# Eight-row loads for part of two tiles, a wider form of the first half's layers, and matmuls ahead of the third unit

### What is the reference?

```python
w = jnp.einsum('bf,of->bo', wfts, ft_w) + ft_b      # wfts, bfts: 1024 x 5120; ft_w: 4 x 5120
b = jnp.einsum('bf,of->bo', bfts, ft_w) + ft_b
acc = stm * jnp.concatenate([w, b], axis=1) + (1.0 - stm) * jnp.concatenate([b, w], axis=1)
l1_x = jnp.clip(acc, 0.0, 1.0)
l2_x = jnp.clip(jnp.einsum('bi,oi->bo', l1_x, l1_w) + l1_b, 0.0, 1.0)      # l1_w: 8 x 8
return jnp.einsum('bi,oi->bo', l2_x, l2_w) + l2_b                          # 1024 x 1
```

### Which lines change?

For tiles 0 and 1 of wfts the last 256 of the 5120 features are left out of the large loads. They come in 32 loads of eight rows (every fourth row): rows 0 to 63 to their own place, rows 64 to 127 to partitions 0 to 63 of a new buffer `moved`. Their own place for the upper rows is set to zero. VectorE turns the parts apart, and TensorE adds the product of `moved` with eight matmuls. Ahead of unit 3, once five of its tiles are turned, TensorE runs 32 matmuls in a loop, into a PSUM tile that is written anew later. The layers of the first 512 rows use 128 columns on 32 partitions (one matmul for each step) instead of 32 columns on four groups of partitions; their copies, clips and the store follow that layout.

```diff
+LOW, LOW_STEP, LOW_T = 8, 4, 2
+LOW_BLOCKS = 8
+LOW_FIRST = BLOCKS - LOW_BLOCKS
+HALF_P = P // 2
+LOW_STARTS = [q * Q + r for q in range(HALF_P // Q) for r in range(LOW_STEP)]
...
+WARM, WARM_T = 16, 5
...
+        moved = sb("moved", [HALF_P, LOW_T, LOW_BLOCKS * Q])
...
-                part = slice(half * HALF_F, (half + 1) * HALF_F)
+                part = slice(half * HALF_F, HALF_F if half == 0 else LOW_FIRST * Q)
                 sp.dma_start(rows[0][:, 0, part], feats[0][:, 0, part]).then_inc(first_loaded[half], 16)
             for t in range(1, TILES):
-                sp.dma_start(rows[t // HALF_T][:, t % HALF_T], feats[0][:, t]).then_inc(row_loaded[t - 1], 16)
+                part = slice(0, (LOW_FIRST if t < LOW_T else BLOCKS) * Q)
+                sp.dma_start(rows[t // HALF_T][:, t % HALF_T, part],
+                             feats[0][:, t, part]).then_inc(row_loaded[t - 1], 16)
+                if t == LOW_T - 1:
+                    for low_t in range(LOW_T):
+                        for p in LOW_STARTS:
+                            own = slice(p, p + (LOW - 1) * LOW_STEP + 1, LOW_STEP)
+                            other = slice(HALF_P + p, HALF_P + p + (LOW - 1) * LOW_STEP + 1, LOW_STEP)
+                            sp.dma_start(rows[0][own, low_t, low_part],
+                                         feats[0][own, low_t, low_part]).then_inc(low_loaded, 16)
+                            sp.dma_start(moved[own, low_t], feats[0][other, low_t, low_part]).then_inc(low_loaded, 16)
...
+            nc.gpsimd.memset(rows[0][HALF_P:P, 0:LOW_T, low_part], 0.0).then_inc(upper_zeroed, 1)
             nc.gpsimd.memset(one_row[:], 1.0).then_inc(row_set, 1)
 
             nc.gpsimd.memset(part_row[:], 1.0 / NQ).then_inc(row_set, 1)
+            pool.wait_ge(upper_zeroed, 1)
...
-                    part = rows[t // HALF_T][:, t % HALF_T, half * HALF_F:(half + 1) * HALF_F]
+                    end = LOW_FIRST * Q if t < LOW_T and half == 1 else (half + 1) * HALF_F
+                    part = rows[t // HALF_T][:, t % HALF_T, half * HALF_F:end]
                     nc.vector.transpose(part, part).then_inc(rows_turned, 1)
+                if t == LOW_T - 1:
+                    dve.wait_ge(low_loaded, 2 * 16 * len(LOW_STARTS) * LOW_T)
+                    for low_t in range(LOW_T):
+                        part = rows[0][0:HALF_P, low_t, low_part]
+                        nc.vector.transpose(part, part).then_inc(low_turned, 1)
+                    part = moved[:].rearrange("p t f -> p (t f)")
+                    nc.vector.transpose(part, part).then_inc(low_turned, 1)
             for t in range(TILES):
...
+            def multiply_moved():
+                weights = w_diag[0:HALF_P].rearrange("p b q s o -> p (b q s o)")
+                for b in range(LOW_FIRST, BLOCKS):
+                    j = b % NQ
+                    nc.tensor.matmul(acc[0][j * Q:(j + 1) * Q, 0:LOW_T * Q],
+                                     weights[:, b * Q - Q // 2:b * Q + Q // 2],
+                                     moved[:, :, (b - LOW_FIRST) * Q:(b - LOW_FIRST + 1) * Q], start=False, stop=False)
...
+                if group == 0:
+                    pe.wait_ge(upper_zeroed, 1)
+                    pe.wait_ge(low_turned, LOW_T + 1)
+                    multiply_moved()
                 pe.wait_ge(rows_turned, (group + 1) * TILES)
                 multiply_rows(group, 1).then_inc(unit_done, 1)
+
+
+            pe.wait_ge(tiles_turned, WARM_T)
+            with pe.Fori(0, WARM):
+                for j in range(2):
+                    nc.tensor.matmul(p_y[1][j * Q:(j + 1) * Q, 0:WARM_T * Q],
+                                     w_diag[:, j].rearrange("p q s o -> p (q s o)"),
+                                     raw[0][:, 0:WARM_T, j * Q:(j + 1) * Q], start=True, stop=True)
...
+            def add_groups_first(side):
+                return nc.tensor.matmul(p_x1[0][0:Q, 0:N // 2], cols[:, C_SEL:C_SEL + Q], mixed[side][:, 0:N // 2],
+                                        start=side == 0, stop=side == 1)
+
+            def layer1_first():
+                return nc.tensor.matmul(p_x2[0][0:Q, 0:N // 2], l1_diag[0:Q, 0:NQ].rearrange("p q h -> p (q h)"),
+                                        x1[0][:], start=False, stop=True)
+
+            def layer2_first():
+                return nc.tensor.matmul(p_y[0][0:NQ, 0:N // 2], l2_diag[0:Q, 0:NQ], x2[0][:], start=True, stop=True)
...
```

More of the change, by code:

```diff
@@ L115, in evaluate @@
         b_sums = sb("b_sums", [P, N // 2])
[L116 to L121, removed]
+        x1_raw = sb("x1_raw", [Q, N // 2])
+        x2_raw = sb("x2_raw", [Q, N // 2])
+        y_raw = sb("y_raw", [NQ, N // 2])
+        x1 = [sb("x1_0", [Q, N // 2]), sb("x1_1", [P, GN])]
+        x2 = [sb("x2_0", [Q, N // 2]), sb("x2_1", [P, GN])]
+        y_out = [sb("y_out0", [NQ, N // 2]), sb("y_out1", [PAIRS, GN])]
         acc = [ps(f"acc{s}", [P, 512]) for s in range(SIDES)]
@@ L132, in evaluate @@
         first_loaded = [sem(f"first_loaded{half}") for half in range(2)]
+        low_loaded = sem("low_loaded")
+        upper_zeroed = sem("upper_zeroed")
+        low_turned = sem("low_turned")
         row_loaded = [sem(f"row_loaded{t}") for t in range(1, TILES)]
@@ L181, in evaluate @@
         halves = out.rearrange("(h b r) o -> h b (r o)", h=2, r=Q)
+        first_out = out.rearrange("(h t q r) o -> h q t (r o)", h=2, q=NQ, r=Q)[0]
         rows = [x[:].rearrange("p (t h) f -> p t (h f)", h=2) for x in raw]
         eye = small[:, S_EYE:S_EYE + Q]
+        low_part = slice(LOW_FIRST * Q, BLOCKS * Q)
         def repeat(part, times):
@@ L234, in _ @@
             pool.wait_ge(y_first_copied, 1)
-            nc.gpsimd.tensor_scalar(y_out[0][:], y_raw[:], cols[0:PAIRS, C_L2B:C_L2B + 1], None,
+            nc.gpsimd.tensor_scalar(y_out[0][:], y_raw[:], cols[0:NQ, C_L2B:C_L2B + 1], None,
                                     ALU.add).then_inc(y_first_ready, 1)
@@ L257, in _ @@
             act.wait_ge(x1_first_sum, 1)
-            nc.scalar.copy(x1_raw[:], p_x1[0][:, 0:GN]).then_inc(x1_first_copied, 1)
+            nc.scalar.copy(x1_raw[:], p_x1[0][0:Q, 0:N // 2]).then_inc(x1_first_copied, 1)
             act.wait_ge(x2_first_sum, 1)
-            nc.scalar.copy(x2_raw[:], p_x2[0][:, 0:GN]).then_inc(x2_first_copied, 1)
+            nc.scalar.copy(x2_raw[:], p_x2[0][0:Q, 0:N // 2]).then_inc(x2_first_copied, 1)
             act.wait_ge(y_first_sum, 1)
-            nc.scalar.copy(y_raw[:], p_y[0][0:PAIRS, 0:GN]).then_inc(y_first_copied, 1)
+            nc.scalar.copy(y_raw[:], p_y[0][0:NQ, 0:N // 2]).then_inc(y_first_copied, 1)
             act.wait_ge(y_first_ready, 1)
-            act.dma_start(halves[0], y_out[0][:]).then_inc(first_stored, 16)
+            act.dma_start(first_out, y_out[0][:].rearrange("q (t r) -> q t r", r=Q)).then_inc(first_stored, 16)
         @block.vector
@@ L348, in _, with add_l1_bias_first @@
                                  start=True, stop=False)
[L350 to L354, removed]
+            def add_l1_bias_first():
+                nc.tensor.matmul(p_x2[0][0:Q, 0:N // 2], l1b_all[:, 0:NQ].rearrange("k a m -> k (a m)"),
+                                 one_row[:, 0:N // 2], start=True, stop=False)
+            nc.tensor.matmul(p_x2[1][:, 0:GN], l1b_all[:].rearrange("k a m -> k (a m)"), one_row[:, 0:GN],
+                             start=True, stop=False)
             def multiply_rows(group, half):
@@ L385, in _, with add_groups, layer1 @@
             multiply(0, HALF_B // 2, HALF_B // 2).then_inc(unit_done, 1)
-            def add_groups(h, side, start=False, stop=False):
+            def add_groups_first(side):
[6 more added lines that the diff above has]
+                return nc.tensor.matmul(p_y[0][0:NQ, 0:N // 2], l2_diag[0:Q, 0:NQ], x2[0][:], start=True, stop=True)
+            def add_groups(side):
                 for g in range(GROUPS):
-                    t = h * HALF_T + g
-                    last = nc.tensor.matmul(p_x1[h][g * Q:(g + 1) * Q, 0:GN], cols[:, C_SEL:C_SEL + Q],
-                                            mixed[side][:, t * Q:(t + 1) * Q], start=start, stop=stop)
+                    t = HALF_T + g
+                    last = nc.tensor.matmul(p_x1[1][g * Q:(g + 1) * Q, 0:GN], cols[:, C_SEL:C_SEL + Q],
+                                            mixed[side][:, t * Q:(t + 1) * Q], start=side == 0, stop=side == 1)
                 return last
-            def layer1(h):
+            def layer1():
                 for g in range(GROUPS):
@@ L398, in layer1 @@
                     last = nc.tensor.matmul(
-                        p_x2[h][part, 0:GN],
-                        l1_diag[part, g * NQ:(g + 1) * NQ].rearrange("p q h -> p (q h)"), x1[h][part, :],
+                        p_x2[1][part, 0:GN],
+                        l1_diag[part, g * NQ:(g + 1) * NQ].rearrange("p q h -> p (q h)"), x1[1][part, :],
                         start=False, stop=True)
                 return last
```

(20 more changed lines are left out.)

### What did one profiled run look like?

How to read it: one execution, slowest core, us unless ns; L and a number is a source line. 1 busy time by engine, 2 the same in 40 slices (tenths; PEclk the granted TensorE clock), 3 DMA queues, 4 the chain that set the end, 5 groups by cost and what they waited for, 6 DMA issues and landing times.

```text
span 110.4 us, 2556 instructions
## 1 busy us (share of the span) xinstructions
PE 51.7 (47%) x1188; PEld 41.6 (38%) x1188; DVE 93.9 (85%) x65; ACT 13.8 (12%) x18; POOL 7.2 (7%) x12
## 2 busy tenths in 40 slices
PE   0097000000069956000039992500089999949971
PEld 0085000000069945000029992400044556828760
DVE  0269949899898947989899999999999999999921
ACT  4269992000000000000000000100000000000100
POOL 8900000000000000000000000010000000010120
PEclk9999999999999999975555799996555999995898
DMA  4999999999999999999999999999999999999300
GB/s 62 381 427 464 415 423 467 393 445 438 401 460 408 421 460 392 445 438 389 423 419 427 418 427 418 427 414 423 414 410 415 414 407 408 397 391 382 119 7 1
DMA packets 6459, 42.20 MB, mean 382 GB/s; under 512 B 785, under 2 KB 2321, under 8 KB 4145
## 3 DMA queue, kind: packets, MB, share of 16 engines
q1 hardware_dynamic: 6368, 41.95, 92.2%
q10 hardware_dynamic: 80, 0.10, 0.3%
HBM read 42.04 MB, written 0.00 MB: 381 GB/s over the span
## 4 chain that ended last, share of the span: by engine, by line
DMA 55%; PE 19%; DVE 16%; issue 4%; SPq 3%; ACT 0%
DMA raw<-wfts 45%; DVE raw L296 13%; PE acc L359 10%; DMA raw<-bfts 10%; PE acc L369 7%; SPq L202 3%; DVE raw L305 3%; SPq L200 1%; PE p_l1w L351 0%; PE p_x L391 0%; PE p_x L398 0%; DVE mixed L319 0%; ACT b_sums L256 0%; PE p_y L405 0%; PE p_stm L391 0%
## 5 line engine op out<-in xcount | busy, mean ns | idle before, releaser
L305 DVE STREAM_TRANSPOSE raw<-raw 128x2560 f32<-128x2560 f32 x16 | 44.6, 2824 | 6.1 <-DMA raw<-wfts 6.1
L296 DVE STREAM_TRANSPOSE raw<-raw 128x2560 f32<-128x2560 f32 (+6 forms) x36 | 45.2, 1331 | 0.2 <-DMA raw<-bfts 0.2
L359 PE MATMUL acc<-raw,w_diag 128*32 128x128 f32 x640 | 22.2, 307 | 38.6 <-DVE raw L305 34.8
L359 PEld LDWEIGHTS acc<-raw,w_diag 128*32 128x32 f32 x640 | 20.9, 126 | 39.7 <-issue 25.3
L369 PE MATMUL acc<-raw,w_diag 128*32 128x128 f32 (+1 forms) x480 | 23.5, 349 | 11.2 <-DVE raw L296 9.5
L369 PEld LDWEIGHTS acc<-raw,w_diag 128*32 128x32 f32 x480 | 15.3, 122 | 18.8 <-DVE raw L296 10.9
L251 ACT COPY w_diag<-w_cols 32x640 f32<-32x640 f32 x8 | 10.4, 1346 | 1.1 <-DVE w_cols L274 1.0
L254 ACT COPY w_sums<-acc 128x256 f32<-128x256 f32 x1 | 0.4, 372 | 53.7 <-PE acc L359 53.7
L225 POOL TENSOR_TENSOR mixed<-w_sums,mix 128x256 f32<-128x256 f32 x1 | 0.7, 725 | 66.0 <-ACT w_sums L254 66.0
L269 DVE COPY to_all<-small 32x128 f32<-32x128 f32 x1 | 0.7, 690 | 5.0 <-DMA small<-params 5.0
L221 POOL MEMSET w_diag<- 128x5120 f32 x1 | 4.4, 4354 | 0.0
(11 more groups left out here) (46 smaller groups left out, 15.8 us busy)
## 6 DMA issues: line engine op xcount, KB each, us to landing
raw<-wfts SPq DMA_DIRECT2D x7, 2560.0 KB, 31.0
raw<-bfts SPq DMA_DIRECT2D x9, 1280.0 KB, 20.9
raw<-bfts SPq DMA_DIRECT2D x6, 640.0 KB, 14.9
raw<-wfts SPq DMA_DIRECT2D x2, 1280.0 KB, 7.5
raw<-bfts SPq DMA_DIRECT2D x4, 480.0 KB, 17.3
raw<-bfts SPq DMA_DIRECT2D x4, 320.0 KB, 15.0
raw<-bfts SPq DMA_DIRECT2D x4, 240.0 KB, 12.2
raw<-bfts SPq DMA_DIRECT2D x4, 160.0 KB, 9.2
```

The costliest lines, as they stand in the source:

```text
L296: return nc.vector.transpose(part, part)
L305: nc.vector.transpose(part, part).then_inc(rows_turned, 1)
L359: done = nc.tensor.matmul(acc[0][j * Q:(j + 1) * Q, group * HALF_T * Q:(group + 1) * HALF_T * Q], w_diag[:, b].rearrange("p q s o -> p (q ...
```

### What were the times without the change?

| what | before |
|---|---|
| time, median of 3 runs (lowest to highest) | 112.13 us (112.01 to 112.39) |
| time of the profiled execution, and its span | 112.3 us, 110.4 us |
| moved by DMA | 42.20 MB, mean 382 GB/s |
| VectorE busy | 93.9 us (85%) |
| TensorE busy (matmul) | 51.7 us (47%) |
| issue of the seven whole-tile loads of wfts on SyncE | 3.61 us |
| issue of the store of 2 KB on SyncE | 0.36 us |

### What was predicted before the run?

The prediction took the loads as the bound, with VectorE following them and TensorE 1.4 us behind. It summed 112.13 - 0.6 (balance) + 0.2 (extra loads) - 0.4 (layers) - 0.2 (matmuls ahead) = 111.1 us, range 110.3 to 112.3.

### What happened to the run time?

New time over old: 1.097, so slower.

The kernel after takes 122.91 us (122.6 to 123.0, 6 runs); the kernel before, in the same runs, takes 112.0 us. The ratio is 1.097, with a 95% interval of 1.0951 to 1.0989: 10.9 us slower. The span of the profiled execution grows from 110.4 to 121.1 us.

A forecast was written before the change was run, and what follows sets the result against it.

The forecast's parts named there:

- the cost of issuing: Small loads before the third tile: 32 issues at about 0.36 us each, 11.5 us, third tile's load out near 14 us.
- the way to the other side: Strongest contrary case: issues, completions and 1 KB packets cost more than the balance gives, ending at 112.9 us; slower had 0.14.
- what 32 loads cost the engines: DMA engines: 32 more loads, each with its own completion, were given 0.2 us of cost.
- VectorE's extra turns of the split parts: VectorE: two extra turns cost some 0.6 us, but before 54 us, where it waits half a microsecond or more per tile.
- The balance of the engines: First term, end of loads: eight-row loads use the early half of the engines, so the last landing comes 0.6 us earlier.
- The layers of the first 512 rows: Second term, TensorE's unbroken last stretch: twelve fewer matmuls in the sum of groups, six fewer in the first layer, 0.4 us gain.
- The matmuls ahead of unit 3: Third term, TensorE: unit 3 starts at full clock and ends about 2 us sooner, counted as 0.2 us of gain.
- The fear that this longer gap leaves the last pieces at the half clock: Third term's caveat, TensorE after unit 3: a longer gap can leave the last pieces at half clock; no separate size.
- The forecast that TensorE had caught up anyway: Third term's limit: TensorE had caught up with VectorE by 96.4 us anyway, so only 0.2 us gain was counted.
- The kernel follows its loads: Whole kernel: VectorE follows the loads, only 0.18 us idle between its last tile stretches; TensorE ends 1.4 us behind it.

### Why was the prediction wrong?

The prediction was 111.1 us, in a range of 110.3 to 112.3 us, with a chance of 0.73 for faster. Measured: 122.91 us against 112.0 us.

**The main cause.** SyncE issues 32 small loads between the second and the third tile of wfts. Each takes it 0.67 us from start to start, 21.5 us in all, so the third tile is issued at 23.62 us. The two tiles queued ahead are through by about 15 us, and from 16 to 24 us the DMA share is 0.03 to 0.12, at 8 to 16 GB/s. The third tile is turned 11.1 us later than before (33.32 against 22.18 us), and nothing later can absorb it, since VectorE and the loads go on side by side without slack to the end. Three runs show it. With the small loads taken out the kernel took 111.82 us against 111.86 us (ratio 0.9992). With the same parts, rows and place, cut into 4 loads instead of 32, it took 113.08 us against 112.14 us. With all 32 loads moved behind the fourth tile, where the queue outlasts their issue, it took 116.32 us against 111.86 us: the hole and 6.6 us of the loss are gone, and what stays is the second cost below.

**The step that failed: the cost of issuing.** The prediction took the 0.36 us of a store of 2 KB as the cost of issuing a load of eight rows, 11.5 us in all, put the third tile's issue near 14 us, just as the queues run dry, and left the case out of the sum, as the way to the other side at 112.9 us. The mechanism was named; its size was off by nearly a factor of two (0.67 us), and here that is most of the 10.9 us, as the loss appears when the issues outlast the queue. With half of the loads (one tile split instead of two), issued by 13.33 us, the kernel took 113.38 us, a loss of 1.5 and not of 5.5 us. A nearer measure stood in the table of the kernel before: seven whole tiles issued in 3.61 us, 0.52 us each. By that, an estimate, 32 loads take 16.5 us and the third tile goes out near 19 us, well behind the 15 us at which the queue is dry. Even this is short of what was measured. Loads with sixteen rows took 0.59 us and with 64 rows 0.60 us of issue, and the last piece of bfts in the kernel before, 128 rows of only 640 bytes, 0.44 us: neither the number of rows up to 64 nor their length accounts for it. The small loads have fewer than 128 rows, and all count on one semaphore where each large load has its own; neither was tried. Why these loads cost more to issue is open.

**A term far too small: what 32 loads cost the engines.** The prediction gave 0.2 us. Where the issue is hidden, the next whole tile was late by 5.06 us with 32 loads of eight rows, by 1.95 us with 16 of eight, by 1.94 us with 16 of sixteen, and by 0.85 us with 4 of 64: 0.12 to 0.21 us a load, the most with 64 rows. With the 32 loads queued in a row, packets of 1 KB had a median of 169 ns, where it is 46 ns in the changed kernel. An estimate from these records: 256 packets of 125 ns on the mean, over eight engines, are 4.0 us on each, where the same 256 KB, at the 26 GB/s of an engine, are 0.6 us on each of sixteen, which gives 3.4 of the 5.06 us. The same working gives only 0.7 of 1.95 us with 16 loads of eight rows and 0.6 of 1.94 us with 16 of sixteen; the rest is not in the packets' own time. In the changed kernel as it stands, most of this second cost hides in the dry stretch. What slows the packets was not isolated. VectorE's extra turns of the split parts took 1.35 us instead of some 0.6 us, but they lay inside its waits: with all 32 loads moved back it still waited 4.01 us behind them.

The Trainium skill, "DMA: Bandwidth & Descriptors", section "Rules for kernel authors", advises for many small transfers: "Coalesce into one large transfer; under 64 KB you're paying mostly overhead". The runs agree: 32 loads of 8 KB lost 10.9 us, 4 loads of 64 KB lost 0.9 us.

**The balance of the engines, taken as 0.6 us of gain.** The imbalance is there as it was read: in the kernel before, eight engines report the last piece landed from 102.56 to 102.97 us, the other eight from 103.47 to 104.43 us. That a load of eight rows uses eight engines holds too. With all 32 loads moved behind the fourth tile, eight engines report the fifth tile from 34.49 to 35.45 us and eight from 38.08 to 39.41 us. It also fits the count of packets in the changed kernel: 512 more than before (6880 against 6368), which is 32 loads times 8 data packets and 8 completions; with sixteen engines completing each load there would be 768. The Trainium skill, "DMA: Bandwidth & Descriptors", section "Why a DMA increments its semaphore by 16 and not by 1", says the same: a load issued by SyncE runs on the largest number of engines up to 16 that divides its rows, on the lowest-numbered ones, and only those report its data. The records here carry no engine numbers, so they show the eight and not which they are. But no run shows a gain. The bytes taken off an engine are worth 0.6 us at most, and the loads that take them over cost eight engines several times that. With the 32 loads moved back the sixth tile was 3.5 us late (45.53 against 42.03 us) where the fifth was 5.06 us late. For this too there are the reports of the engines. In the kernel before one engine falls behind at the sixth tile: fifteen report it by 40.36 us, one at 42.01 us. With the loads moved back one engine falls behind there as well (43.05 us, where seven report by 41.34 us), but by the order of the reports it is one of the eight without small loads, and the other eight report later still, from 44.17 to 45.51 us. So the 1.55 us that the kernel before waits there for its one late engine are not added to the delay. At the last piece of bfts the sixteen reports then lie 4.7 us apart (104.44 to 109.11 us) instead of 1.9 us: the small loads did not level the engines, they set eight of them back by more than the imbalance.

**The layers of the first 512 rows, taken as 0.4 us of gain.** Fewer matmuls were counted and their width was not. With the wide layers as the only change the kernel took 112.05 us against 111.86 us (interval of the ratio 0.9997 to 1.0049): no gain. In the chain of work that ended last, the wide sum held 0.77 us in 4 records, the 15 small ones 0.24 us, as the small ones overlap with other matmuls; from the first of them to the bias that follows it took 0.94 instead of 0.69 us. GpSimd's clip of a tile with four times the columns took 0.64 instead of 0.31 us. It was on the chain of that profiled execution, which was 0.9 us above the median; how much of this counts in the other executions is not shown.

**The matmuls ahead of unit 3, taken as 0.2 us of gain.** They did what was forecast: the granted clock from 80 to 84 us was 1.00 instead of 0.50 with them, and unit 3 took 8.84 instead of 11.4 us. TensorE then waited 2.58 us for VectorE. The fear that this longer gap leaves the last pieces at the half clock did not come true: from 100 to 102 us the granted clock was 1.00, where it was 0.50 before. Both parts together, without small loads, gave 111.82 us against 111.86 us. The forecast that TensorE had caught up anyway held; the 0.2 us were not to be seen. With the wide layers alone, without these matmuls, it was 112.05 us; the 0.23 us between the two are not settled as a gain.

**What held.** The kernel follows its loads: VectorE's idle time after the eighth tile of wfts is 0.19 us in the changed kernel and 0.18 us before, and the last 27 pieces took it 23.09 us and 23.17 us. That is why a hole of some 8 us in the loads, and the slow start after it, comes out at the end in full. The prediction put this into its sum only as a gain.

### What carries over to other kernels?

When loads are issued by one engine into a deep queue, compare the time of the issues (here 0.67 us for each small load) with the time that the queued bytes last (here some 12 us for two tiles of 2.6 MB at 430 GB/s), before anything is put in between; 16 loads, issued in 11 us, lost 1.5 us of the time, and 32 of them, issued in 21.5 us, lost 10.9 us. Splitting a load to shift a few KB between DMA engines had to pay here 0.12 us or more for each extra load. And where an engine waits for another's data anyway, as TensorE here, a faster unit only lengthened its next wait (2.58 us).

### What did the runs show of the hardware that was not expected?

- Issuing a load of 8, 16 or 64 rows of 1 KB on SyncE took 0.62, 0.59 and 0.60 us, but a whole tile of 128 rows of 20 KB 0.43 us, and the last piece of bfts, 128 rows of 640 bytes, 0.44 us: the loads of 128 rows were the cheaper ones to issue at either size.
- Sixteen queued small loads delayed the next tile by 1.95 us, thirty-two by 5.06 us, more than twice as much. The last 128 of the 256 packets of 1 KB took 184 to 196 ns on the mean, where a packet of a load served alone took 44 ns (median) or 58 ns (mean), and packets of 1280 bytes in the last stage, from loads of 128 rows, took 55 ns with all engines busy.
- The DMA engines don't fall behind together. In the kernel before, fifteen report the sixth tile of wfts within 0.4 us and one 1.65 us later; two are late at the seventh (47.67 and 48.11 us, the others by 46.46 us), and eight at the last piece of bfts. What holds them up is not shown.
